# Down units of the feed-forward part moved from around a cross attention into its groups

**Profiler page.** The page is one execution under the profiler, slowest core; times in us unless marked ns, Lnnn a source line. Parts: engine busy times, 40 slices in busy tenths (PEclk is TensorE's granted clock), DMA queues, the critical chain, the costliest instruction groups (busy, mean ns, idle before and its releaser), DMA issues.

```text
span 1846.5 us, 33792 instructions
## 1 busy us (share of the span) xinstructions
PE 1614.5 (87%) x12078; PEld 1093.9 (59%) x12078; DVE 1204.3 (65%) x2839; ACT 890.2 (48%) x1673; POOL 310.7 (17%) x497
## 2 busy tenths in 40 slices
PE   6899985888989899898989898989898989898987
PEld 5666653565555556565656565656565656565656
DVE  2599976666666666666656575757575666666663
ACT  4588862444444434344435353535444444444443
POOL 4366632010101010101101010101010101010101
PEclk9999997999898989898989898989999899999999
DMA  6344432010101010101010101010101010001010
GB/s 228 138 174 178 175 154 81 24 35 23 34 17 39 11 45 0 57 0 51 6 51 6 45 11 45 11 45 11 45 11 45 11 34 23 34 23 34 23 34 23
DMA packets 37603, 94.14 MB, mean 51 GB/s; under 512 B 4656, under 2 KB 18512, under 8 KB 37200
## 3 DMA queue, kind: packets, MB, share of 16 engines
q1 hardware_dynamic: 34304, 83.98, 12.8%
q0 software_dynamic: 2272, 9.19, 1.3%
q10 hardware_dynamic: 1008, 0.73, 0.1%
HBM read 55.88 MB, written 38.01 MB: 51 GB/s over the span
## 4 chain that ended last, share of the span: by engine, by line
PE 60%; DVE 13%; ACT 7%; issue 4%; DVEq 0%; POOL 0%; ACTq 0%; POOLq 0%
PE bank L1130 12%; PE bank L1110 12%; PE bank L1206 11%; DVE QP L1426 9%; ACT Pt L982 5%; PE bank L1216 4%; PE bank L1186 4%; PE bank L1314 3%; PE bank L1119 3%; PE bank L1153 3%; PE bank L1103 3%; PE bank L1125 2%; PE bank L1195 1%; DVE dead L1364 1%; ACT val L1011 1%
## 5 line engine op out<-in xcount | busy, mean ns | idle before, releaser
L1426 DVE TENSOR_REDUCE QP<-bank 128x4 f32<-128x1024 f32 x256 | 307.3, 1222 | 138.6 <-PE bank L1125 136.6
L982 ACT ACTIVATE Pt<-bank 128x1024 f32<-128x1024 f32 x256 | 262.2, 1024 | 231.0 <-PE bank L1130 231.0
L1130 PE MATMUL bank<-QKT 32*128 32x256 f32 x2048 | 308.9, 421 | 54.3 <-ACT Pt L982 35.5
L1130 PEld LDWEIGHTS bank<-QKT 32*128 32x128 f32 x2048 | 184.0, 193 | 171.7 <-ACT Pt L982 107.9
L1206 PE MATMUL bank<-X3T,w_gu 128*128 128x256 f32 x1088 | 274.2, 386 | 0.6 <-ACT X3T L1001 0.6
L1125 PE MATMUL bank<-QKT 32*128 32x256 f32 x2048 | 256.7, 402 | 0.0
L1206 PEld LDWEIGHTS bank<-X3T,w_gu 128*128 128x128 f32 x1088 | 193.9, 191 | 44.3 <-issue 21.0
L1186 PE MATMUL bank<-Pt,VP 128*32 128x256 f32 x2048 | 156.7, 429 | 12.5 <-DVE O L1439 8.6
L1125 PEld LDWEIGHTS bank<-QKT 32*128 32x128 f32 x2048 | 156.5, 185 | 5.4 <-issue 5.4
L492 PEld LDWEIGHTS bank<-Fh,E 128*128 128x128 f32 x1024 | 119.0, 191 | 54.4 <-issue 53.3
L1216 PE MATMUL bank<-w_down,hid 128*128 128x256 f32 x544 | 142.3, 384 | 1.0 <-DVE hid L1450 1.0
(11 more groups left out here) (264 smaller groups left out, 2807.3 us busy)
## 6 DMA issues: line engine op xcount, KB each, us to landing
o<-stored SPq DMA_DIRECT2D x68, 512.0 KB, 3.2
stored<-o SPq DMA_DIRECT2D x64, 512.0 KB, 2.6
src<-in_fside SPq DMA_DIRECT2D x17, 256.0 KB, 2.7
out_dram<-res SPq DMA_DIRECT2D x17, 256.0 KB, 2.2
X<-in_x SPq DMA_DIRECT2D x16, 256.0 KB, 6.8
qB<-in_cond POOLq DMA_DIRECT2D x1, 2048.0 KB, 7.4
w_gu<-in_gu_wT POOLq DMA_DIRECT2D x1, 2048.0 KB, 16.2
w_down<-in_down_wT POOLq DMA_DIRECT2D x1, 1024.0 KB, 18.0
```

The source lines that it names most:

```text
L982: nc.scalar.activation(Pt[:, g % 2, 2 * pair:2 * pair + 2].rearrange("p j t c -> p (j t c)"), psum[:, 4 * 512:6 * 512], ACT.Exp).then_inc( ...
L1130: return nc.tensor.matmul(ps[4 + j % 2][:, kt * C:(kt + 1) * C], QKT[j * HP:(j + 1) * HP, g, C + kt * P:C + (kt + 1) * P], QKT[j * HP:(j + ...
L1426: nc.vector.tensor_reduce(QP[:, :, 4 * g + j:4 * g + j + 2, MAX_COL].rearrange("p t h -> p h t"), psum[:, j * 512:(j + 2) * 512].rearrange ...
```

**Old kernel.**

- time, median of 3 runs: 1854.42 us (1847.78 to 1868.27)
- profiled execution, its own time: 1848.3 us
- its span: 1846.5 us
- TensorE matmul busy: 1614.5 us (87%)
- VectorE busy: 1204.3 us (65%)
- ScalarE busy: 890.2 us (48%)
- GpSimd busy: 310.7 us (17%)
- chain that ended last, by engine: PE 60%, DVE 13%, ACT 7%, issue 4%
- mean granted clock of TensorE: 0.955 of full speed

**Reference program.**

```python
x = rmsnorm(tokens, attn_norm_w)                 # modulated by FiLM
tokens = tokens + merge_heads(masked_attn(q, k, v, valid)) @ out_w.T + out_b      # self attention, 16 heads of 16
query = rmsnorm(tokens, sq_norm_w)
attended = merge_heads(masked_attn(cq, ck, cv, svalid)) @ mha_out_w.T + mha_out_b # cross attention, keys from seq_tokens
update = attended * valid_rows
gate = jax.nn.sigmoid(jnp.concatenate([tokens, update], axis=-1) @ gate_w.T + gate_b)
tokens = tokens + gate * update
h = rmsnorm(tokens, ffn_norm_w)
g, val = jnp.split(h @ gu_w.T + gu_b, 2, axis=-1)
return tokens + jax.nn.silu(g) * val @ down_w.T + down_b
```

**Change tried.** The same 16 down units stand in another order relative to the other work. Between the two attentions stand four in place of seven, behind the first scores of the cross attention two in place of three, inside its four groups eight in place of three, and behind it two in place of three.

```diff
                     pe.wait_ge(hid_ok, at(b, MT, 7))
-                    down(b, 0, range(0, 3), DOWN_BANK)
+                    down(b, 0, range(0, 2), DOWN_BANK)
                     turn(5, tok1, tok1T_ps, ready=(tok1_ok, b))
-                    down(b, 0, range(3, 5), DOWN_BANK)
+                    down(b, 0, range(2, 3), DOWN_BANK)
                     pe.wait_ge(X2T_ok, b + 1)
                     for tt in range(NT):
                         project(QUERY_BANKS[tt], 0, tt, XT, w_min, 0, L).then_inc(cq_ps, 1)
-                    down(b, 0, range(5, 7), DOWN_BANK)
+                    down(b, 0, range(3, 4), DOWN_BANK)
                     pe.wait_ge(cq_ok, at(b, 2, 2))
...
                     def cross_fill(where, g=None):
                         if where == "maxima":
+                            down(b, 0, range(4, 6), DOWN_BANK)
+                        if (where, g) == ("turned", 0):
+                            down(b, 0, range(6, 7), DOWN_BANK)
+                        if (where, g) == ("first pair", 0):
                             down(b, 0, range(7, 8), DOWN_BANK)
-                            down(b, 1, range(0, 2), DOWN_BANK, L)
-                        if where == "turned" and g < 3:
-                            down(b, 1, range(g + 2, g + 3), DOWN_BANK, L)
+                        if where == "second pair" and g < 3:
+                            down(b, 1, range(2 * g, 2 * g + 1), DOWN_BANK, L)
+                        if where == "turned" and g >= 1:
+                            down(b, 1, range(2 * g - 1, 2 * g), DOWN_BANK, L)
                     attention(b, 1, cross_fill)
...
-                    down(b, 1, range(5, 8), DOWN_BANK, L).then_inc(down_ps, 1)
+                    down(b, 1, range(6, 8), DOWN_BANK, L).then_inc(down_ps, 1)
```

**Forecast.** The prediction took TensorE and the chain through it to set the pace; 8 us from the border plus 18 us from the clock, off 1854 us, gave 1828 us, range 1790 to 1852 us.

**Effect.** The edit saved 3.4% of the run time.

| | before | after |
|---|---|---|
| time, median | 1852.33 us (1847.78 to 1868.27, 4 runs) | 1792.57 us (1791.05 to 1793.40, 4 runs) |
| span of the profiled execution | 1846.5 us | 1789.2 us |
| mean granted clock of TensorE | 0.955 | 0.990 |
| ratio to before, 95% interval | | 0.9662 [0.9603, 0.9720] |

What follows compares the result with a forecast made beforehand.

Steps and rivals of the forecast that it cites:

- The border between the two attentions, 8 us: Between the attentions, TensorE busy without a gap: three units leaving save 0.5 us an iteration, 8 us in sixteen.
- the unit that left the place behind the cross attention: Behind the cross attention: one down unit less gains nothing, since X ends last there.
- The units fit into TensorE's waits in the cross attention: In the cross attention's groups: units land in waits (0.60, 1.11, 1.37 us), and the loop is not lengthened.
- the opposing case: Five new places delay the chain 0.3 us each, 24 us less 8, clock unchanged: 1870 us; slower by over 1%: 0.07.
- What a fall costs, about 4 us: Fourth group of the cross attention: clock at 0.50 for about 9.8 us costs some 4 us an iteration.
- the larger term: TensorE's clock: work added just before the fourth group may keep full clock, 4 us an iteration where kept, 18 us allowed.
- How many falls go: Fourth group of the cross attention: full clock kept in four or five of sixteen iterations, 18 us.
- a clock that never falls: Case for the whole kernel: if TensorE's clock never falls, the time is about 1790 us.

**Why the prediction was right in its terms and wrong in its size.**

The main cause: the down units that the change puts into groups 1 to 3 of the cross attention keep TensorE's clock at 2.4 GHz, where before it fell to 1.2 GHz in the last group in eleven of the sixteen iterations. With those three units an iteration emptied out of the kernel after it took 1830.4 us in place of 1792.6; with only such units added to the kernel before, nothing taken away, it took 1808.6 us in place of 1852.

**The border between the two attentions, 8 us: right.** The prediction said that of the three units leaving the border one is saved in full (0.43 us), one turns into a wait for a copy, and one gives about 0.1 us, 0.5 us an iteration. An iteration without a fall went from 91.74 to 91.24 us. The steps behind it are seen as well: from the down units to the transposes 1.29 us became 0.86, the projection behind them now waits 0.50 us for ScalarE, and from the transposes to the first group of the cross attention 9.66 us became 9.59. That makes 0.50 us, so the unit that left the place behind the cross attention gained nothing, as predicted.

**The units fit into TensorE's waits in the cross attention: right.** One of its four groups follows the next after 5.68 us before and after, and with all five new places filled by extra units and the border left alone the iteration without a fall stayed at 91.73 to 91.75 us. So the opposing case, a delay of 0.3 us at each new place, did not come: five such delays would have been 1.5 us an iteration.

**What a fall costs, about 4 us: right in size.** Iterations with one fall in the last group are mostly 95.5 to 95.6 us long against 91.74, so 3.8 us. By the durations: sixteen value matmuls take 1.94 us in the fall and 1.07 us without.

**How many falls go: this step failed.** The prediction named the clock as the larger term, and allowed for full clock in four or five of the sixteen iterations, 18 us. In the profiled execution all falls of the loop went, and the eleven slow intervals had held 47.4 us over the clean length. The prediction had priced a fall in one iteration and had not counted the iterations that have one. The trace of the kernel before shows eleven; at 3.8 us each that is an estimate of 42 us to be won, and no row gave a reason to take less than half of it. Nor did a row say that all of them would go. Every iteration gets the same units, and still a count in between is possible: among the eight kernels tried, each with the same work in all its iterations, the late falls number 0, 9, 11, 15 or 16 and the early ones 0, 2, 4, 7 or 12.

The prediction's time for a clock that never falls, about 1790 us, is close to the 1792.6 us measured, in part by luck. It leaves 56 us to the clock, which is fourteen iterations at 4 us. The loop gave 47.4 us, and 2.9 us more came from ahead of the loop, which the change does not touch.

**What the prediction did not see.** It read one kind of fall. There are two: the late one begins in the last group of the cross attention, the early one at the end of its first. Filling only group 0 of the kernel before left the late fall in fifteen iterations and the time at 1857 us; filling only groups 1 to 3 removed the late fall from all, and left an early one in four. In eight kernels with the places filled and emptied in all combinations, each kind is there in the four with its own places empty and in none of the other four. Ahead of a late fall TensorE was busy 4.54 us of 5.7 in groups 1 and 2; with their places and that of group 3 filled it was busy 4.98 us there and no late fall came. Taking the units out of the border and placing them behind the first scores and behind the cross attention, with the groups as before, is worse than doing nothing: 1882 us, with both falls in most iterations. The 0.5 us an iteration saved in the border is small against that.

The page "TensorE: Matmul & The Clock Gate" of the Trainium skill says in "Part 1: The HAM clock gate" that the throttled clock is the default and that "activity releases the throttle", with only a half and a full rate. The trace agrees on the two rates: stretches well inside a fall read 0.50, those outside 1.00, and what lies between spans an edge. The section "A second HAM failure mode: psum-queue depth-cycling" of the same page of the Trainium skill tells of another kernel, in which short idle times between groups of matmuls were frequent enough to make the clock swing. The trace agrees: TensorE's longest single wait in the groups of the kernel before is 1.4 us, the late fall was there in eleven iterations, and with units in those waits it was in none.

**What stays open.** Why a kernel with empty places falls in some iterations and not in others isn't settled. The intervals repeat in patterns (with groups 1 to 3 emptied in the kernel after: 95.0, 95.0, 94.9, 91.25, 91.24, 95.0, 95.0, 91.25, 91.25 us), which suggests that the place of the iteration in time has a part in it; no run tested that by itself. TensorE's busy time alone does not order the cases: group 0, once filled, is busy 4.43 us of 5.7 and no early fall comes, while 4.54 us in each of groups 1 and 2 goes ahead of a late one. Nor is it known why the shorter border with the groups as before brought twelve early falls and not two; it also changed the waits behind the first scores and the end of the iteration. Which of the three units in groups 1 to 3 is needed was not tried, nor whether it is the shortened waits or the added work that counts. And the 2.9 us ahead of the loop are likely chance: in the eight profiled executions, whose program is the same there, this part took 344.9 to 347.8 us. Before, the granted clock was 0.91 from 20 to 40 us and 0.96 from 60 to 100 us, and 1.00 in both after.

**What to carry to other kernels.**

Where the granted clock of TensorE falls at a fixed place in a loop, look at the stretch ahead of it for short, frequent waits, and try independent matmuls in them. In this kernel that was worth 3.8 us a fall, against 0.5 us an iteration for the critical path that was shortened. Before moving work, check what its absence does where it stood: the same shorter border cost 30 us where its units went behind the first scores and behind the cross attention, and came with a gain of 60 us where they went into the groups. And size a term of the clock by counting: how many iterations of the trace have a fall, times what one costs, is what can be won. Where no row says how many of them go, say so, and let the range reach from none to all.

**What was not expected of the hardware.**

Matmuls that only repeat work made the kernel faster: five repeated units an iteration took it from 1852 to 1801 us. And there are two falls in one iteration, which begin about 14 or 17 us apart where both occur, and each answers to its own places: filling those of one did not remove the other (0 early and 15 late falls with group 0 filled, 4 early and 0 late with groups 1 to 3 filled, 2 and 11 with neither). The spread of the runs of the kernel before goes with the clock too: 1830.45 us with a mean clock of 0.967, 1853.08 us with 0.950, 1867.37 us with 0.941; the kernel after stays within 2.4 us at 0.988 to 0.990.
